# The row of the second group's maxima is fetched earlier in the queue, and two value rows move into attention's first key tile

### What is the reference?

```python
def attn(x):                       # q, k, v, o projections carry a bias and a rank-16 update
    q, k, v = _split(lora_linear(x, Wq, ...)), _split(lora_linear(x, Wk, ...)), _split(lora_linear(x, Wv, ...))
    scores = einsum('bhqd,bhkd->bhqk', q, k) * SCALE
    out = einsum('bhqk,bhkd->bhqd', softmax(scores, axis=-1), v)
    return lora_linear(out, Wo, ...)
x = x + 0.5 * ffn(_layernorm(x))   # gated MLP plus 8 retrieved experts of 512
x = x + attn(_layernorm(x))
x = x + 0.5 * ffn(_layernorm(x))
```

### What does the change do?

The DMA that fetches the row of maxima for group 1 is issued behind stack 2 and in front of stack 3 and the three loads of the output projection, instead of behind all of them; the output projection's loads stand behind the row of group 2. Value rows 14 and 15 and the maxima steps 4 and 5 of group 1 are computed inside key tile 0 of group 0, which no longer waits for ScalarE's last copy of value rows. The turn of group 0's maxima and their negation each stand one step earlier, and ScalarE copies the last pair of value rows behind the first four exponentials.

```diff
-    EARLY = 6
+    EARLY, EARLY_IN_FRONT = 6, 4
@@ sync queue
             sp.wait_ge(proj.rows_done, TILES)
-            for s in (2, 3):
-                stacks[s].load(sp, proj, s)
-                load_ones(s)
-            project.load(sp, dram)
             for g in range(GROUPS - 1):
+                if g == 0:
+                    stacks[2].load(sp, proj, 2)
+                    load_ones(2)
                 load_maxima(g + 1)
+                if g == 0:
+                    stacks[3].load(sp, proj, 3)
+                    load_ones(3)
+                elif g == 1:
+                    project.load(sp, dram)
@@ tensor: mix
                         if g:
                             pe.wait_ge(mixed_out, g)
+                        else:
+                            pe.wait_ge(proj.rows_out, TILES // 2)
@@ tensor
+            def first_key_tile():
+                for half in range(2):
+                    score(0, 2 * half)
+                    max_scores(1, EARLY_IN_FRONT + 2 * half)
+                    score(0, 2 * half + 1)
+                    value_rows(TILES - 2 + half)
+                    max_scores(1, EARLY_IN_FRONT + 2 * half + 1)
...
-            for m in range(EARLY):
+            for m in range(EARLY_IN_FRONT):
                 max_scores(1, m)
-                value_rows(10 + m)
                 if m == 1:
                     turn_group_max(0)
-            pe.wait_ge(proj.rows_out, TILES // 2)
+                value_rows(10 + m)
...
+                    if g == 0 and kt == 0:
+                        first_key_tile()
+                        continue
@@ scalar
-            for r in range(JT // 2, JT - 2):
-                value_rows(r)
+            value_rows(4)
             negate_maxima(0)
-            for r in range(JT - 2, JT):
-                value_rows(r)
+            value_rows(5)
+            value_rows(6)
...
                         exponential(g, i)
                         if i == COPY_AFTER and g:
                             copy_mixed(g - 1)
+                        elif i == COPY_AFTER:
+                            value_rows(7)
```

More of the change, by code:

```diff
@@ L1697, in _ @@
                     score(g, 4 * kt + 1)
-                    if g or kt:
-                        mix(*divmod(g * KEY_TILES + kt - 1, KEY_TILES), 0)
+                    mix(*divmod(g * KEY_TILES + kt - 1, KEY_TILES), 0)
                     score(g, 4 * kt + 2)
@@ L1702, in _ @@
                     score(g, 4 * kt + 3)
-                    if g or kt:
-                        mix(*divmod(g * KEY_TILES + kt - 1, KEY_TILES), 1)
+                    mix(*divmod(g * KEY_TILES + kt - 1, KEY_TILES), 1)
             mix(GROUPS - 1, KEY_TILES - 1, 0)
```

### Where does the old version spend its time?

How to read it: one execution, slowest core, us unless ns; L and a number is a source line. 1 busy time by engine, 2 the same in 40 slices (tenths; PEclk the granted TensorE clock), 3 DMA queues, 4 the chain that set the end, 5 groups by cost and what they waited for, 6 DMA issues and landing times.

```text
span 848.8 us, 14292 instructions
## 1 busy us (share of the span) xinstructions
PE 811.8 (96%) x5424; PEld 518.8 (61%) x5424; DVE 681.1 (80%) x1116; ACT 473.1 (56%) x898; POOL 188.5 (22%) x202
## 2 busy tenths in 40 slices
PE   4799999999999989999999999999999999999996
PEld 4687888887876433333333444443358787888885
DVE  5898778787699969999999888889836877876854
ACT  3444333342442768888888888888963243333322
POOL 2451202021011023333332421143430201120200
PEclk9999999999999979999999999999999999999999
DMA  8010000000050432223333222210000000000000
GB/s 272 26 51 1 0 1 1 1 2 0 1 88 1 71 59 39 39 39 63 64 64 63 40 39 38 55 36 26 26 2 1 1 2 25 0 25 1 2 25 25
DMA packets 19300, 27.86 MB, mean 33 GB/s; under 512 B 4576, under 2 KB 13600, under 8 KB 19232
## 3 DMA queue, kind: packets, MB, share of 16 engines
q1 hardware_dynamic: 19040, 26.56, 14.2%
q10 hardware_dynamic: 192, 0.39, 0.2%
HBM read 12.09 MB, written 2.10 MB: 17 GB/s over the span
## 4 chain that ended last, share of the span: by engine, by line
PE 85%; DVE 7%; ACT 4%; issue 2%; DMA 1%; POOL 0%; SPq 0%; DVEq 0%; ACTq 0%
PE front_ps L1601 16%; PE front_ps L1584 13%; PE max_ps L1544 6%; PE ffn_gate_ps L48 5%; PE ffn_out_ps L731 5%; PE ffn_gate_ps L50 5%; PE ffn_gate_ps L49 5%; PE ffn_out_ps L733 5%; PE ffn_out_ps L732 5%; PE ffn_up_ps L50 3%; PE ffn_up_ps L48 3%; PE ffn_up_ps L49 3%; ACT probs L1724 2%; PE ffn_mix_ps L711 2%; DVE norm_xn L139 1%
## 5 line engine op out<-in xcount | busy, mean ns | idle before, releaser
L1803 DVE TENSOR_REDUCE maxima<-max_ps 128x2 f32<-128x1024 f32 x256 | 311.2, 1223 | 36.2 <-PE max_ps L1544 33.4
L1724 ACT ACTIVATE probs<-front_ps 128x512 f32<-128x512 f32 x512 | 277.0, 597 | 42.6 <-PE front_ps L1584 33.2
L847 ACT ACTIVATE ffn_tanh<-ffn_gate_ps 128x512 f32<-128x512 f32 x96 | 57.4, 598 | 222.3 <-PE ffn_gate_ps L50 222.3
L1601 PE MATMUL front_ps<-probs,values 128*32 128x256 f32 x2048 | 165.1, 395 | 4.2 <-ACT mixed_t L1729 3.8
L1080 DVE SCALAR_TENSOR_TENSOR ffn_gated<-ffn_tanh,ffn_gate_ps 128x512 f32<-128x512 f32 x96 | 65.6, 684 | 65.3 <-ACT ffn_tanh L847 65.1
L1601 PEld LDWEIGHTS front_ps<-probs,values 128*32 128x32 f32 x2048 | 41.0, 108 | 96.3 <-issue 57.3
L1584 PE MATMUL front_ps<-q_stack,k_stack 49*128 49x512 f32 x256 | 96.5, 455 | 3.3 <-issue 2.6
L1544 PE MATMUL max_ps<-ffn_xlo,ffn_xhi 48*128 48x512 f32 x256 | 95.7, 455 | 0.0
L1584 PE MATMUL front_ps<-ffn_xhi,ffn_xlo 49*128 49x512 f32 x256 | 91.5, 455 | 0.0
L1484 POOL TENSOR_TENSOR inverse_sum<-turned,minus_one 128x16 f32<-128x16 f32 x15 | 43.7, 2913 | 214.4 <-ACT turned L1736 214.4
L1544 PE MATMUL max_ps<-k_stack,q_stack 48*128 48x512 f32 x256 | 88.1, 455 | 0.2
(11 more groups left out here) (204 smaller groups left out, 1289.3 us busy)
## 6 DMA issues: line engine op xcount, KB each, us to landing
q_stack<-block SPq DMA_DIRECT2D x48, 64.0 KB, 2.3
ffn_xhi<-block SPq DMA_DIRECT2D x48, 64.0 KB, 2.3
ffn_xlo<-block SPq DMA_DIRECT2D x48, 64.0 KB, 2.3
k_stack<-block SPq DMA_DIRECT2D x42, 64.0 KB, 2.3
x_sb<-in_x SPq DMA_DIRECT2D x4, 512.0 KB, 7.4
out<-x_sb SPq DMA_DIRECT2D x4, 512.0 KB, 2.9
ffn_out_rows<-in_down SPq DMA_DIRECT2D x4, 256.0 KB, 4.8
weights_again<-in_gate SPq DMA_DIRECT2D x2, 512.0 KB, 3.5
```

The lines of the kernel that those rows point to most:

```text
L1601: mm = pe.matmul(mixed_ps[strip:strip + STRIP, at:at + HALF // 2], values[g % SLOTS][:, kt, j, :], probs[:, (g * KEY_TILES + kt) % PROBS, ...
L1724: act.activation(probs[:, tile % PROBS, j, half * HALF:(half + 1) * HALF], score_ps[:, n % RING, :], ACT.Exp, scale=SCORE_SCALE).then_inc( ...
L1803: v.reduce_max(maxima[:, g % 2, m // 2, m % 2, :], max_ps[:, m % 2, :, :], axis=AXIS_X).then_inc(pair_max, 1)
```

### How long did it take before?

| what | value |
|---|---|
| time, 3 runs | median 857.75 us (856.52 to 865.47) |
| profiled execution | 850.94 us, span 848.8 us |
| PE busy | 811.8 us (96%) |
| DVE busy | 681.1 us (80%) |
| ACT busy | 473.1 us (56%) |
| POOL busy | 188.5 us (22%) |
| maxima by DVE (L1803) | 256 of 1223 ns; 36.2 us idle before them, 33.4 of it ended by PE |
| exponentials by ACT (L1724) | 512 of 597 ns |
| chain that ended last | PE 85%, DVE 7%, ACT 4%, issue 2%, DMA 1% |
| mean granted TensorE clock | 0.991 |

### Faster or slower?

Change in run time: -1.2%.

The changed kernel takes 844.36 us (median of 4 executions, 844.09 to 845.04) beside 857.13 us for the kernel before (853.36 to 865.47). The ratio is 0.9884, with a 95% interval from 0.9841 to 0.9927: faster by 1.2%; the interval holds a gain of 1%. In a later comparison the ratio was 0.9902 (0.9859 to 0.9944). A ratio leaves out executions more than 1.5% above the fastest of their kernel, which for the kernel before are those at a mean granted clock of 0.970 or less. Those that stay in still spread from about 850 to 860 us for the kernel before, so its profiled execution (850.94 us) stands at the lower end.

A forecast was written before the change was run, and what follows sets the result against it. TensorE was taken as full in attention, so only its idle or slowed stretches could be won. 2.6 (pause) + 4.1 (low clock) + 1.0 (first key tile) = 7.7 us, from 857.75 to 850.0 us; 845.5 to 854.0 in eight cases of ten.

The forecast's parts named there:

- The pause and the low clock: Start of group 1 in attention: TensorE's pause costs 2.6 us and, if it caused the low clock, 4.1 us more.
- the turn of the mixed values: Turn beside four half key tiles at the start of group 1: some 0.45 us, within 5.4 us at full clock.
- Stack 3 in time: Sync queue, groups 0 to 1: stack 3 loads until about 305 us and is first read near 311, so in time.
- The strongest way to a slower kernel: Stack 3 too late for its maxima in group 1, longer pause and low clock: about 861 us; slower had 0.04.
- The first key tile: Key tile 0 of group 0: 0.69 us of waiting for ScalarE's copy goes, reductions start without the gap; estimated 1.0 us.
- The base of the sum: Whole kernel: the 7.7 us gain was taken from 857.75 us, giving 850.0 us.
- within 1%: Whole kernel: changed time within 1% of the kernel before, chance 0.54; the 1% line lay at 849.2 us.
- faster by over 1%: Whole kernel: gain beyond the 1% line at 849.2 us, chance 0.42.

### Why was the prediction right, and where it was off?

**The main cause.** The row of group 1's maxima left the sync queue behind 24 loads of stacks and three of the output projection, and TensorE stood still for 2.58 us at the start of group 1, with the clock at half for some 9.5 us behind it. With the order of the queue alone changed the kernel took 844.6 to 845.7 us and the ratio was 0.9916 (0.9887 to 0.9945), against 0.9884 (0.9841 to 0.9927) for the whole change; in a second comparison the order alone had 0.9931 (0.9917 to 0.9946) and the whole change 0.9902 (0.9859 to 0.9944). With that order alone put back the gain was gone: 1.0008 (0.9977 to 1.0039). In the traces the stretch around the start of group 1, between the turns of group 1's and group 2's maxima, fell from 27.26 to 20.97 us with the whole change and to 20.97 us with the order alone.

**The pause and the low clock: right.** They were put at 2.6 + 4.1 = 6.7 us; the two traces give 6.29 us between the turns of group 1's and group 2's maxima. The rest is small: the turn of the mixed values takes 0.58 us at full clock where 0.45 was put, and a wait of 0.27 us for ScalarE's copy of them came to light. The prediction left open whether the pause caused the low clock. With the wait kept and 11 needless matmuls in it, the traced execution had the clock at 1.00 behind the wait and took 847.5 us, 3.4 us less than the 850.94 us before: in that execution neither the wait for the row nor the transfers beside it lowered the clock. Taken with the other traces this points to the idleness: four traced executions in which TensorE stood still there, for 1.43 to 3.65 us, had half the clock behind it, and seven in which it did not (three with the late row and the pause filled, four with the row in time) had the full clock at group 1's start. In the untouched kernel the clock fell within the pause itself. Six of the ten executions with the 11 matmuls still lost clock, at 851.7 us and above, and were not traced. TensorE at half clock is at 1.2 instead of 2.4 GHz; the half key tiles took 2.16 us each instead of 1.24, less than double. Every part of one stretched alike (from score to score 0.59 us instead of 0.34, a mix 1.01 instead of 0.57); why it is 1.7 times and not twice is not shown.

The Trainium skill, "TensorE: Matmul & The Clock Gate", section "HAM oscillation — how this bites in real kernels", describes waits for a DMA after which TensorE's clock is at half rate and the next matmuls start cold, that is, at the lower clock. The traces agree in kind, at 0.51 of the clock behind 2.58 us of idleness and 0.57 behind 1.43 us. The waits in its example are put at about 3 to 5 us; here shorter ones were enough.

**Stack 3 in time: right.** The strongest way to a slower kernel was that stack 3, now behind the row, would come too late. Its last loads were issued by about 304.1 us and its rows of ones by 305.5, it is first read at about 312.8 us (ten half key tiles, a turn and the short wait behind 299.44), and TensorE showed no wait there.

**The first key tile: right in kind, too large.** The estimate was 1.0 us; the first pair of traces gives 0.68 us, and over ten traces with the old or the new tile it is 0.5 us. The wait of 0.69 us for ScalarE's copy went, but of the four maxima steps that now stand in that tile one waits 0.39 us for VectorE, which needs 1.22 us for each. The estimate counted TensorE's idle time and did not ask whether VectorE could take the steps that fast.

**The base of the sum: off, by the chance of three executions.** The 7.7 us were taken from 857.75 us, the median of three, but the terms were read in an execution of 850.94 us. The three were long ones: of 63 later executions of the kernel before 44 were shorter than the shortest of them (856.5 us). The 50 of these 63 that lie within 1.5% of the fastest have a median of 851.4 us and a mean of 852.6, at mean clocks from 0.992 down to 0.974; eleven of the changed kernel have 844.6 and 844.7, all between 843.9 and 845.7 us. So the gain is 6.9 us by the medians, close to the 6.6 us of the traces, and 7.9 us by the means, since some executions of the kernel before lose more clock than the traced one. The prediction has no term for that. The first ratio, 0.9884 or some 9.9 us, rests on four executions before of 853.4 to 865.5 us and is the largest of these figures. The ratio applied to 857.75 us gives 847.8 us; the plain median of 844.4 lies 1.1 us under the stated range. Taken from the traced execution, the sum gives 850.94 - 7.7 = 843.2 us, beside 844.09 measured. Of the chances, "within 1%" had 0.54 and "faster by over 1%" 0.42; with 1.2% and 1.0% measured, and 1% inside both intervals, the runs do not settle which it is.

**What the spread is, in part, stays open.** Most of it goes with the late row: the three kernels that have the row late and something in the pause still had more than half of their executions 3 us and more above the best, also with the new first key tile (ratio 1.0000, 0.9975 to 1.0026). Where the clock is lost there was traced once only: with the pause filled by 14 whole-array matmuls one execution of 857 us had half the clock from 283 to 303 us, behind the first key tile and ahead of the row. That cannot come from a row that is late after it, and what brought it is not known: six other traces with the same wait of 0.69 us in that place kept the full clock. With the new queue order and the old first key tile two of eleven executions took 857 us; with the whole change none of eleven did, which chance alone may give.

### What carries over to other kernels?

A queue that works in order of its program should not hold a small transfer that the next stage waits for behind large ones that nobody needs yet: here moving 8 KB past 17 transfers gave nearly all of the gain. Price an idle gap of TensorE at the gap and the slow stretch behind it, here 2.6 and 3.7 us, if the clock column shows one; and look at the clock column before reading "busy 9.00 of 9.00". Where the times of a kernel spread by more than the forecast gain, take the base of the sum from the execution in which its terms were read, and not from the median of a few others: here the two lay 6.8 us apart.

### What was not expected of the hardware?

A pause of TensorE as short as 1.43 us had half clock behind it, and in one execution the clock fell behind a wait of 0.69 us and a thinly filled key tile, for 20 us, while in six other traces, two of them of the kernel before, the same wait had none. Once down in attention, the clock stayed there for 9.5 us and for 20 us although TensorE was busy without a gap, with matmuls of 48 and 49 rows and of 32 columns of the array. Early in the trace of the kernel before, where the matmuls fill all 128 rows and columns, the clock also fell within an idle stretch, of 4.49 us:

```profile
32.55 1.09 PE L149 MATMUL ffn_mix_ps<-ident,norm_xn 128*128 128x128 f32 x4 [4.49 <-DVE norm_xn L139]
```

There it was back at full by about 35.4 us, 2.8 us after the work began. Whether the shape of the matmuls makes that difference is not shown: with the new order alone the same early low stretch lasted until about 37 us. And the same program lost between 0.8% and 2.6% of its mean clock from one execution to the next, and up to 4.7% in the longest, where eleven executions of the changed kernel kept to 0.994 to 0.997.
